# Thirteen more idle-bank matmuls between the last tile stages and the first expert jobs

**Trace summary.** The page is one execution under the profiler, slowest core; times in us unless marked ns, Lnnn a source line. Parts: engine busy times, 40 slices in busy tenths (PEclk is TensorE's granted clock), DMA queues, the critical chain, the costliest instruction groups (busy, mean ns, idle before and its releaser), DMA issues. The chain is left out here.

```text
span 250.1 us, 9539 instructions
## 1 busy us (share of the span) xinstructions
PE 220.4 (88%) x3357; PEld 184.2 (74%) x3360; DVE 187.4 (75%) x794; ACT 148.9 (60%) x349; POOL 128.1 (51%) x200
## 2 busy tenths in 40 slices
PE   8889999999999999999999998877998899899600
PEld 2677877887877877877877865556998799899500
DVE  2657677889889889888787986888795877667323
ACT  2365767877877877877877876525433355555300
POOL 1112213414536746847745455767477777656620
PEclk9999999999999999999999999985899999999955
DMA  7896999400000000000000000067766988776556
GB/s 221 242 346 265 413 409 405 185 3 4 3 25 14 11 26 16 11 24 19 24 11 16 12 13 26 24 202 229 211 193 201 268 277 239 237 253 205 181 174 171
DMA packets 24526, 36.31 MB, mean 145 GB/s; under 512 B 3726, under 2 KB 14225, under 8 KB 24224
## 3 DMA queue, kind: packets, MB, share of 16 engines
q1 hardware_dynamic: 20272, 29.98, 36.6%
q0 software_dynamic: 2272, 4.27, 4.9%
q10 hardware_dynamic: 1936, 1.46, 1.9%
HBM read 21.26 MB, written 14.89 MB: 145 GB/s over the span
## 5 line engine op out<-in xcount | busy, mean ns | idle before, releaser
L1918 POOL TENSOR_TENSOR rstd<-var,cst 128x1 f32<-128x1 f32 (+1 forms) x32 | 20.8, 650 | 69.0 <-DVE var L1316 49.4
L2019 POOL DMA_INDIRECT results<-y_sb,meta x39 | 38.8, 994 | 16.2 <-DVE xw_sb L1689 7.8
L506 PE MATMUL six<-gT_sb,gu_sb 128*128 128x128 f32 x312 | 44.2, 289 | 0.5 <-ACT gT_sb L983 0.4
L506 PEld LDWEIGHTS six<-gT_sb,gu_sb 128*128 128x128 f32 x312 | 40.1, 202 | 1.0 <-issue 0.6
L1977 POOL DMA_INDIRECT slots<-pay,slot_i x32 | 34.2, 1070 | 9.6 <-issue 5.6
L1103 ACT ACTIVATE jsilu<-six 128x256 f32<-128x256 f32 x39 | 15.0, 384 | 19.4 <-PE six L506 18.8
L506 PE MATMUL six<-downT_sb,hidT 128*128 x156 | 24.2, 282 | 1.6 <-DVE hidT L1672 1.5
L1672 DVE TENSOR_TENSOR hidT<-jsilu,six 128x256 f32<-128x256 f32 x39 | 16.2, 417 | 11.1 <-PE six L506 9.2
L1029 ACT ACTIVATE etanh<-six,xscale 128x1024 f32<-128x1024 f32 x16 | 17.8, 1114 | 8.5 <-PE six L506 8.5
L506 PEld LDWEIGHTS six<-downT_sb,hidT 128*128 128x128 f32 x156 | 20.7, 195 | 2.5 <-issue 2.3
L506 PEld LDWEIGHTS six<-wo_sb,oT_sb 128*128 128x128 f32 x128 | 15.5, 191 | 6.5 <-issue 6.5
(11 more groups left out here) (157 smaller groups left out, 526.6 us busy)
## 6 DMA issues: line engine op xcount, KB each, us to landing
gu_sb<-in_guT SPq DMA_DIRECT2D x39, 256.0 KB
slots<-empty_sb SPq DMA_DIRECT2D x16, 528.0 KB, 5.9
g_sb<-slots SPq DMA_DIRECT2D x39, 66.0 KB
ctxT_all<-in_ctxT SPq DMA_DIRECT2D x1, 1024.0 KB, 9.6
downT_sb<-in_downT SPq DMA_DIRECT2D x1, 1024.0 KB, 8.7
y_all<-results SPq DMA_DIRECT2D x4, 256.0 KB, 3.6
x_all<-in_x SPq DMA_DIRECT2D x2, 320.0 KB, 3.7
results<-y_sb,meta POOLq DMA_INDIRECT x39
```

The costliest lines, as they stand in the source:

```text
L506: return pe.matmul(o, lhsT=l, rhs=r, start=start, stop=stop, **kw)
L1918: nc.gpsimd.tensor_tensor(dst, src, half[:, 0:dst.shape[1]], ALU.pow).then_inc(semaphore, 1)
L2019: nc.gpsimd.indirect_dma_start(results, bass.IndirectOffsetOnAxis(meta[j % (2 * RING)][:, 0:1].bitcast(I32), 0), y_sb[k][:, :], None, boun ...
```

**Timings so far.**

| what | before |
|---|---|
| median of 3 runs | 252.33 us (251.87 to 253.49) |
| profiled execution: its own time | 251.89 us |
| profiled execution: span | 250.1 us |
| TensorE (PE) busy | 220.4 us, 88% |
| VectorE (DVE) busy | 187.4 us, 75% |
| ScalarE (ACT) busy | 148.9 us, 60% |
| GpSimd (POOL) busy | 128.1 us, 51% |

**Task.**

```python
x = x + attn(layernorm(x))             # 8 heads, causal, 64 tokens a sequence
x = x + xattn(layernorm(x), ctx, ctx)  # softmax(10 * tanh(u)), masked, 16 heads
# mixture of experts, on xf = layernorm(layernorm(x)) * gamma + beta
probs = softmax(clip(xf @ router_w.T))
topk_p, topk_i = top_k(probs, 2)
for eid in range(8):
    xe = xf * dense_gate[:, eid:eid + 1]
    gate, up = split(xe @ gate_up_w[eid].T)
    out = out + (silu(gate) * up) @ down_w[eid].T
x = x + out
```

**Change tried.**

`idle_bank` is the PSUM bank that also holds the query projection (`qp_bank`) and, from job 2 on, every third job's `gate_up` result. Thirteen calls' worth of `mm(dst, warm[:, 0:P], warm[:, :])` are added at four places of TensorE's queue.

```diff
+            idle_bank = quad[:, 1]
+
             def keep_warm(n, dst):
...
             turn_xn(14)
             pe.wait_ge(early_ready, 1)
             rank(12)
+            keep_warm(2, idle_bank)
             turn_a(15)
             route(14)
+            keep_warm(3, idle_bank)
             cross_project(15)
+            keep_warm(4, idle_bank)
             turn_g(0)
             gate_up(0)
             turn_xn(15)
             turn_g(1)
             route(15)
+            keep_warm(4, idle_bank)
             gate_up(1)
             turn_g(2)
             down(0)
```

**Predicted.** Bound: the wait chain from last scatters to job 13's load, not TensorE itself. 0.85 us plus about 0.5, less 0.3 and some VectorE contention, made about 0.7 us: 251.6 us, range 250.0 to 253.9 us.

**After the run.** Change in run time: -1.0%.

The changed kernel took 250.25 us (median of 20 executions, 248.31 to 253.8) against 252.85 us for the kernel before, measured again beside it (median of 20, 251.68 to 253.97). The ratio is 0.9896, 95% interval 0.9871 to 0.992: faster by 1.0%, 2.6 us. The two intervals overlap from 0.9911 to 0.992; from the two ratios the gain is 1.5 to 2.6 us. A ratio leaves out executions over 1.5% above the fastest of their kernel, here five of the twenty after and none before, and a median leaves out none, so the two can differ. The medians alone give 0.9897.

A forecast was written before the change was run, and what follows sets the result against it.

The forecast's parts named there:

- The main cause: TensorE's granted clock: 0.50 during gate_up(2) before; if thirteen warming matmuls fail to hold it, near 252.8 us.
- Where it acts: TensorE's queue: rank(14) stands behind down(0), turn_g(3) and gate_up(2), and the last scatters need the ranks.
- the 0.85 us that was forecast: Eight gate_up(2) passes ahead of the ranks: 1.91 us at clock 0.50, 1.06 us at 1.00, giving 0.85 us.
- the sum: Gains ahead of the ranks less deductions: rank, scatters, job 13 and the end about 0.7 us earlier, so 251.6 us.
- 0.5 us for `down(0)` and `turn_g(3)`: TensorE work ahead of rank(14): about 0.5 us more gained if the clock holds.
- a delayed router of tile 15: The first five added matmuls delay cross_project(15) and the router of tile 15 by an estimated 0.3 us.
- some contention on VectorE: On a busy VectorE: some contention taken off the gain, with no size of its own given.
- The deductions: Taken off the gain ahead of the ranks: 0.3 us of delay by added matmuls, and some contention on VectorE.
- The path that the forecast named: Chain of waits from the last scatters of routed rows, landing at 186.02 us, to the load of job 13.
- run without a stop from about 195 us: TensorE after the load of job 13: claimed to have no waits from about 195 us on.
- The rival: Gap before 195 us grows, clock falls; ten microseconds at half clock cost 5 us: 257 us; slower by over 1%, 0.12.

The follow-up runs named there:

- second measurement: The changed kernel once more, unedited, in a second set on another chip beside the kernel before: 250.66 us, ratio 0.9942 (0.9911 to 0.9974).

**Why the prediction missed the size.**

**The main cause, as forecast.** In the kernel before, TensorE's granted clock fell to 0.50 near 166.7 us and stayed there to about 176.9 us; the thirteen added matmuls keep it at 1.00. The pair run on the same chip shows what this is worth: with the thirteen matmuls of 512 columns the kernel took 0.9942 (0.9911 to 0.9974) of the time before, with the same thirteen instructions cut to 8 columns 1.0002 (0.9971 to 1.0033), and the clock fell again. On another chip the 8-column kernel had first measured 0.9948 (0.9913 to 0.9982), with the same fall of the clock; so the clock is the main cause, and a smaller share of the instructions themselves isn't excluded. On that chip the kernel with only nine of the thirteen, at a median clock of 0.970, took 0.9954 (0.9923 to 0.9984) and was no faster than the one with 8 columns, at 0.959. The same number of extra instructions at the program's start gave 1.0005 (0.9964 to 1.0045), so their number and a shifted program, by themselves, bring no gain.

The Trainium skill, in "TensorE: Matmul & The Clock Gate", Part 1, says that the clock has two levels, 1.2 and 2.4 GHz, set by how busy the array has lately been. The trace agrees on the levels: the windows inside each stretch show 0.50 or 1.00, and values between only where a window spans the change.

**Where it acts, as forecast.** The router's ranks of tiles 14 and 15 stand in TensorE's queue behind `gate_up(2)`, whose eight passes went from 1.91 to 1.06 us, the 0.85 us that was forecast. The ranks came 1.35 us earlier, counted from the last `cross_attend` ahead of the change, and with them the slot numbers and the final table. Shown by ten profiles: in five with a fallen clock the ranks started 14.0 to 15.2 us after that `cross_attend`, in five with a full one 12.7 to 12.9 us.

**The step that failed: the sum.** The forecast gave 0.85 us for `gate_up(2)` and 0.5 us for `down(0)` and `turn_g(3)`, and took off 0.3 us for a delayed router of tile 15 and some contention on VectorE, which leaves about 0.35 us for that: 0.7 us, so 251.6 us. Measured were 250.25 us and 2.6 us of gain, and about 1.5 us in a second measurement. The deductions were wrong, and the sum stopped too early:

- The deductions of 0.65 us. The added matmuls did delay `cross_project(15)` by 0.26 us, but at the router matmuls of tile 15 only 0.13 us of it was left, and `down(0)`, which waits for what follows, started 11.34 us after the last `cross_attend`, against 11.31 us before. VectorE lost nothing either: from the ranks to the issue of the last scatter it took 6.54 us, against 6.68 us before. Without the deductions the sum is 1.35 us. The ranks came 1.35 us earlier in the profiles of the kernel before and the changed kernel, and 1.7 us on average over five profiles with a fallen clock and four with a full one.
- The sum stopped at the ranks. The final table also waits for the row counts, which stand behind `turn_g(4)` and `gate_up(3)`. In two of the five profiles with a fallen clock `gate_up(3)` ran at half speed too (1.91 and 1.92 us), and the table came 10.6 and 10.2 us behind the ranks instead of 9.3 to 9.5 us. In the other three this term was small. The final table came 2.1 us earlier on average (22.1 against 24.2 us), and 1.4 us in the profiles of the kernel before and the changed kernel.

How this becomes the kernel's time was only partly settled. Counted from the last `cross_attend`, TensorE ended 1.4 us earlier on average (72.0 us in three profiles with a full clock and no padding, 73.4 us in five with a fallen one), and the span ended 1.6 us earlier (85.8 against 87.3 us). This fits the second measurement; the first, 2.6 us, is above it, and where the rest of it comes from stays open. Single profiles don't separate: the closest two end at 72.31 us with a full clock and 72.37 us with a fallen one.

The path that the forecast named runs from the last scatter to the load of job 13. Its first part holds: the last scatter was issued 19.3 to 20.4 us after the last `cross_attend` in four profiles with a full clock, and 20.6 to 22.6 us in five with a fallen one. The load carries the gain only on average. It started 24.5 us after the last `cross_attend` in four profiles with a full clock and 25.7 us in five with a fallen one, but 24.90 against 25.03 us in the changed kernel and the one before, as the last scatter took 4.59 us to land instead of 3.22. Nor does TensorE run without a stop from about 195 us, as the forecast had it: in the kernel before it waited 0.78 us for rows near 218 us and 0.29 us near 231 us. TensorE's waits for job rows behind 197 us move between none and 1.3 us from profile to profile of the kernels without padding, as much as the gain itself. That the early jobs' own work on TensorE isn't the limit is shown by the time: the changed kernel with eight more matmuls behind the final table took 0.9905 (0.9873 to 0.9938), and the 0.995 or more that their 1.8 us would bring if it were lies outside. How far a later scatter alone takes the gain back stayed open: with the slot numbers 1.56 us later the kernel took 0.9936 (0.9902 to 0.997), which fits no loss as well as a loss of more than 1 us.

**What half or more of the lost clock cost: nothing.** The mean granted clock rose from 0.957 (median of 35 executions of the kernel before) to 0.978, 0.021 of 250 us: about 5 us of clock. The kernel gained half of that or less, as TensorE waits for others in this stage: with the full clock it was busy for only 1.06 of the 2 us from 174 to 176 us. The same page of the Trainium skill, under "HAM oscillation — how this bites in real kernels", counts the penalty as the throttled time times one half. By this the 10 us at 0.50 would be an estimated 5 us; the runs show that this is an upper bound here.

**The rival.** The forecast named a fall of the clock ahead of 195 us as the way to a slower kernel. In the changed kernel's two profiles it didn't come. Its two slowest executions of twenty, 253.8 and 252.62 us, also had the two lowest mean clocks, 0.965 and 0.971; they have no trace, so where the clock fell in them isn't known. One trace shows that such a fall is real, near 197 us: in an execution of 254.67 us of the kernel with later slot numbers, whose median was 251.07 us, TensorE was busy for 0.84 us from 196 to 198 us, and then the clock was 0.50:

```profile
196.00:198.00 2.00, 0.84 (x3) 0.83 0.85 248
198.00:200.00 2.00, 2.00 (x12) 0.50 0.96 325
```

(These windows are of TensorE alone: busy us, granted clock, share of the DMA engines, GB/s.)

**What to carry to other kernels.**

A fallen TensorE clock is charged by what stands in TensorE's queue ahead of the results that others wait for: add up all of it at both speeds, down to the last such result, and follow a delay to the point where the path joins before taking it off: here 0.26 us had shrunk to 0.03 us there. Matmuls that nobody reads cost little where TensorE waits anyway; 512 columns each held the clock here, and 8 columns each did not. To tell a half-per-cent change from chance, run a copy of the old kernel beside it, count stages in the traces from an event ahead of the change, and repeat a surprising ratio before explaining it: two kernels measured twice here moved by 0.005 each.

**What the runs showed of the hardware.**

- The clock fell with TensorE mostly busy: in the kernel before it went to 0.50 near 166.7 us though its longest single wait since 160 us was 0.48 us, with 3.63 of 5 us busy from 160 to 165 us. Once held, it stayed at 1.00 through single waits of 1.52 us and 2.17 us.
- TensorE stood still inside a group of matmuls near 42 us, for 1.39 us in the changed kernel, 1.11 us in a copy of the one before, and not at all in the first profile before. The DMA engines were full then (400 GB/s), but so they were in that first profile (403 GB/s). The profile names no releaser, and the cause was not looked for.
- The last scatter of 128 rows, issued at the same point of the program, landed after 3.22 to 3.40 us in four profiles and 4.59 us in another. The cause was not looked for.
